# Decoder block on eight cores: block-diagonal keys of the second cross batch made by VectorE and GpSimd, with new stage orders

## The chip, the cores and the metric

One Trainium2 chip; the kernel runs on 8 cores, each with its own 4 of the 32 batch rows, and no core speaks to another. The metric is the device time in microseconds of the slowest core.

## The reference

A decoder block in float32. With `ln` a layer norm without weights, for each batch row of 256 tokens x 256 channels:

```python
x = x + attn(ln(x))              # self-attention
x = x + xattn(ln(x), ctx, ...)   # cross-attention on 120 context rows
x = x + ffn(ln(x))               # 8 experts, the 2 best of each token
```

The self-attention has 16 heads of 64 over 4 key groups, with rotary positions. An index branch scores each pair of tokens with 4 small heads and keeps the 64 best keys of each query; gates from the same input multiply the values and the output. The cross-attention, which the change touches, is

```python
q, k, v = heads(query @ wq + bq), heads(ctx @ wk + bk), heads(ctx @ wv + bv)   # 16 heads of 16
logits = q @ k.T / 4 + where(mask, 0, -1e9)
attn = softmax(logits) * group_prob
x = x + (attn @ v) @ wo + bo
```

(the mask is applied as `(mask - 1) * 1e9`). The router of the feed-forward part picks 2 of 4 groups of 2 experts, then 2 experts, and adds `w_e * (silu(x @ gate_e) * (x @ up_e)) @ down_e`.

## The kernel before

All matmuls that count are done in three products: each float32 operand is split into a high half ("h", rounded) and a low half ("l", the remainder), and h*h, h*l and l*h are added up in PSUM. So most tensors exist twice, and after an evacuation ScalarE writes the high half and VectorE or GpSimd subtracts to get the low one.

The work is cut into small stages, named by kind, batch row and indices: `c_l.1.0.0` is the stage `c_l` of batch row 1 with the arguments 0, 0. Two lists written out in the source, `SELF_ORDER` (713 stages) and `CROSS_ORDER` (503), give the order. Each engine walks the same list and issues its own share of each stage, so a list fixes the order in each engine's queue, and semaphores hold an instruction until its inputs are there or its buffer is free. An engine never overtakes: what stands behind a waiting instruction waits too. The PSUM banks are dealt out in turn, in the order of the list as well (class `Fills`): `fc` has 4 banks for the cross-attention, `ff` 4 for the feed-forward part.

`self_attention` runs the self-attention of all four batch rows and, towards its end, the first half of the cross-attention of row 0 (stages `x_...`) and the norm and queries of row 1 (`y_...`). Then `cross_and_feed` runs the rest. All engines meet between the two.

In the cross-attention the 16 heads have 16 channels each, so 8 heads lie in the 128 partitions of one key tile (index `c`, 0 or 1). To multiply the queries with the keys of 4 heads in one matmul, the keys are laid out block-diagonally: the tile `kbd` holds for each of 4 heads a copy of the 120 keys in which only this head's 16 channels are not zero. The stages of one batch row `k`:

- `c_kv.k`: TensorE projects keys and values of the context, VectorE adds the bias (`kf`, `vf`).
- `c_kb.k.c`: GpSimd splits key tile `c` into halves (`key_halves`, L1324 to L1332). SyncE waits for it and issues 8 DMAs, one per head, which copy the halves of the head's 16 channels into their place in `kbd` (L1374 to L1383). The zeros around them stay from batch row 0, whose blocks are made in the self part by a multiplication of the halves with a constant 0/1 pattern (`x_kb`, L275 to L283; `c` = 0 on VectorE, `c` = 1 on GpSimd).
- `c_l.k.f.t`: TensorE multiplies queries (half `f`, token tile `t`) with the blocks (L1960), two banks at a time. `c_s`: VectorE subtracts the row's maximum into `lm` and keeps it (L1764). `c_e`: ScalarE takes the exponentials and their sums (L1535). `c_p`: TensorE transposes them (L1972), VectorE multiplies with the group probabilities (L1782).
- `c_r`, `c_re`, `c_rb`: the reciprocal sums, spread by GpSimd, transposed by TensorE, copied by ScalarE. `c_o`: values (L1995). `c_ol`: VectorE scales them (L1795). `c_oh`: ScalarE and GpSimd split the result (L1554, L1450).
- `c_w.k`: the output projection (12 matmuls at the shared line L1908), evacuated by VectorE (L1804). `c_n2`: 14 small steps of the second norm on VectorE (L1614 and L1816 to L1820), `c_x2`: the normalised rows (L1636), `c_x3`: their transposes (L1920). `f_cp` copies the sum for later on ScalarE.
- `f_gt`, `f_g2`, `f_rt`: the router. `f_gu`, `f_gv`, `f_cb`, `f_h`, `f_hh`, `f_dn`: the experts. They start when `c_x3` is done, and the feed-forward part of row `k` is mixed with the cross-attention of row `k+1`.
- `c_ns`, `c_norm`, `c_xn`, `c_xt`, `c_q`: the first norm and the queries of a later row. `w_down`: the down projection's weights are split, 4 pieces on ScalarE and GpSimd (L1416). `c_xb`: GpSimd adds the output bias to the rows that `c_w` will need.

SyncE walks the list for its DMAs only: the contexts (`c_ct`), the masks (`c_ng`), the group probabilities (after the last `c_p` of a row), the key blocks and the stores. In the self part, the stages used below are `b_s` (logits), `b_e` (exponentials on ScalarE), `b_t` (transposes), `b_w0`, `b_w1a`, `b_w1b` (output projection) and `w_next` (ScalarE's copies of the weights of the second part, five pieces, L499). 

Of the kernel before, what the change touches and what calls it, by code (L numbers as in the profile page):

```python
# [135 lines left out]
def ordered(text):  # L136
# [15 lines left out]
    a_r0.0.4 w_split.0.8 a_r1.0.2 a_m0.0.5 a_si.0.1 b_qx.0.0 a_m1.0.3 a_r0.0.5 b_og.0.0 a_r1.0.3 a_m0.0.6 a_r0.0.6
    a_m1.0.4 a_r1.0.4 b_og.0.1 b_kx.0.0 w_split.0.9 a_m1.0.5 b_pj.0.1.1 a_m0.0.7 a_r0.0.7 a_r1.0.5 a_xn.1 b_og.0.2
    b_pj.0.2.0 b_s.0.0 a_m1.0.6 b_og.0.3 b_mk.0.0 a_r1.0.6 b_m.0.0.0 a_xt.1 b_m.0.0.1 a_m1.0.7 b_qx.0.1 b_e.0.0
    b_pj.0.2.1 b_kx.0.1 a_r1.0.7 a_vg.1.0 b_mk.0.1 b_n.0.0 b_s.0.1 b_m.0.1.0 b_m.0.1.1 a_iq.1 a_wt.1 a_ik.1 a_ns.2.0
    b_e.0.1 b_n.0.1 a_vg.1.1 b_m.0.2.0 b_pj.0.3.0 b_m.0.2.1 b_s.0.2 b_qx.0.2 b_kx.0.2 a_s0.1.0 b_t.0.0.0 b_m.0.3.0
# [2042 lines left out]
```

## Time and profile before

| | us |
|---|---|
| runs shown: median (lowest, highest) | 404.93 (404.4, 439.12) |
| the profiled execution | 404.69 |
| its span, slowest of 8 cores | 402.9 |
| spans of the cores | 400.3 to 402.9 |
| TensorE busy (share of the span) | 368.3 (91%) |
| VectorE busy | 345.5 (86%) |
| ScalarE busy | 266.8 (66%) |
| GpSimd busy | 210.8 (52%) |
| last instruction of the self part ends, first of the cross part starts | 248.4, 248.7 |

The span is the time from the first to the last instruction of a core; the time of an execution is 1.8 us longer here. All times of the trace count from the span's start, on the slowest core. In the profile PE is TensorE (PEld its weight loads), DVE VectorE, ACT ScalarE, POOL GpSimd, SPq SyncE's queue. Busy shares are averages over stages with different limits, and TensorE's matmuls last twice as long where the granted clock is at the lower of its two levels, 1.2 instead of 2.4 GHz (0.50 in the profile).

### The profile page before, as it was taken

Reading aid. Unit: us, or ns where it says so; the run is one execution under the profiler, and the core shown is the slowest. Engines: PE = TensorE matmul, PEld = TensorE weight load, DVE = VectorE, ACT = ScalarE, POOL = GpSimd, SP = SyncE. Lnnn points to the kernel's source line nnn. Section 1 sums busy time; section 2 is a strip of 40 time slices with the busy share of each in tenths; the row PEclk is TensorE's granted clock in tenths of the full one; section 3 lists DMA queues with packets and bytes.
Section 4 is the critical chain, followed back from the end, with each engine's and each line's share of the span. In section 5 each row is a group of like instructions: output and inputs, shape, how many; then the busy total and the mean of one; then the engine's idle time right before and its main releaser. Section 6 shows DMA issues by size and latency. Waiting matters only on the chain. (4 is left out here: it accounts for less than half of the span.)

```text
span 402.9 us, 9963 instructions; the slowest of 8 cores (400.3 to 402.9 us)
## 1 busy us (share of the span) xinstructions
PE 368.3 (91%) x3040; PEld 316.5 (79%) x3040; DVE 345.5 (86%) x1438; ACT 266.8 (66%) x872; POOL 210.8 (52%) x343
## 2 busy tenths in 40 slices
...
PEclk9979999999999999999999999967999999999999
...
DMA packets 10543, 14.11 MB, mean 35 GB/s; under 512 B 5020, under 2 KB 7932, under 8 KB 10364
## 3 DMA queue, kind: packets, MB, share of 16 engines
...
## 5 line engine op out<-in xcount | busy, mean ns | idle before, releaser
L459 POOL TENSOR_TENSOR s_sm<-s_sm,s_rinv 128x512 f32<-128x512 f32 x64 | 67.6, 1079 | 28.4 <-DVE s_rinv L925 28.3
L622 ACT ACTIVATE s_sm<-s_sm,s_nm 128x256 f32<-128x256 f32 x128 | 63.8, 505 | 6.2 <-DVE s_nm L916 6.1
L916 DVE CUSTOM_DVE_ANT_0 s_sm<-s_ps,s_mb 128x256 f32<-128x256 f32 x128 | 48.1, 419 | 6.9 <-PE s_ps L957 3.2
L1535 ACT ACTIVATE w_raw<-w_raw,nmx 128x120 f32<-128x120 f32 x112 | 42.9, 386 | 8.7 <-DVE nmx L1764 7.7
L1908 PE MATMUL x_ps<-x_x2th,wh 128*128 128x256 f32 (+1 forms) x136 | 40.7, 300 | 1.6 <-DVE x_x2tl L1643 1.5
L636 ACT ACTIVATE s_pt<-s_ps 128x512 f32<-128x512 f32 x64 | 36.8, 594 | 5.9 <-PE s_ps L1136 5.6
L1136 PE MATMUL s_ps<-idn,s_sm 128*128 128x128 f32 x256 | 38.0, 278 | 1.1 <-ACT s_pt L636 1.1
L1477 POOL TENSOR_TENSOR x_hrl<-x_hf,x_hrh 128x256 fp32r<-128x256 f32 x32 | 22.9, 735 | 30.7 <-ACT x_hrh L1591 30.1
L1908 PE MATMUL x_ps<-x_x2tl,wh 128*128 128x256 f32 (+1 forms) x136 | 38.5, 283 | 0.0
L1908 PE MATMUL x_ps<-x_x2th,wl 128*128 128x256 f32 (+1 forms) x136 | 38.5, 283 | 0.0
L957 PE MATMUL s_ps<-s_pt,s_va 128*64 128x256 f32 x256 | 34.0, 390 | 1.3 <-DVE s_nm L916 0.7
L1136 PEld LDWEIGHTS s_ps<-idn,s_sm 128*128 128x128 f32 x256 | 28.4, 141 | 8.0 <-issue 5.9
L957 PE MATMUL s_ps<-xnth,wh 128*128 128x256 f32 x96 | 30.4, 316 | 3.1 <-issue 1.7
L468 POOL TENSOR_TENSOR s_otl<-s_on,s_oth 128x256 fp32r<-128x256 f32 x32 | 23.4, 737 | 13.7 <-ACT s_oth L649 10.8
L957 PE MATMUL s_ps<-wh,xnth 128*128 128x384 f32 (+1 forms) x80 | 28.7, 358 | 1.2 <-DVE xntl L746 1.2
L957 PE MATMUL s_ps<-xnth,wl 128*128 128x256 f32 x96 | 28.8, 300 | 0.0
L957 PE MATMUL s_ps<-xntl,wh 128*128 128x256 f32 x96 | 28.7, 299 | 0.0
L1908 PEld LDWEIGHTS x_ps<-x_x2th,wh 128*128 128x128 f32 (+1 forms) x136 | 24.9, 183 | 4.2 <-DVE x_x2tl L1643 2.0
L451 POOL TENSOR_TENSOR s_rs<-front_f,s_t 128x320 f32<-128x320 f32 x32 | 28.0, 876 | 0.0
L854 DVE MAX8 s_top<-front_f 128x8 f32<-128x256 f32 x64 | 26.3, 420 | 0.4
L957 PE MATMUL s_ps<-wl,xnth 128*128 128x384 f32 (+1 forms) x80 | 26.2, 327 | 0.0
L957 PE MATMUL s_ps<-wh,xntl 128*128 128x384 f32 (+1 forms) x80 | 26.0, 326 | 0.0
...
## 6 DMA issues: line engine op xcount, KB each, us to landing
...
kbd<-front_r SPq DMA_DIRECT2D x48, 15.0 KB, 1.8
```

What stands on the lines that cost most here:

```text
L451: nc.gpsimd.tensor_tensor(rs[:, g % 2, t, 0:ROT], t1[:, t, :], t2[:, t, :], ALU.add).then_inc(summed, 1)
L459: nc.gpsimd.tensor_tensor(two, two, rinv[:, u % DEEP, 2 * j:2 * j + 2].unsqueeze(2) .broadcast_to([P, 2, L]), ALU.mult).then_inc(pr_ready[ ...
L468: nc.gpsimd.tensor_tensor(to[1], on[:, u % 2, :, :], to[0].bitcast(F), ALU.subtract)\
L622: ins = nc.scalar.activation(sm[:, u % DEEP, h, :], sm[:, u % DEEP, h, :], ACT.Exp, bias=nm[:, u % DEEP, h:h + 1], scale=-1.0, accum_out=r ...
L636: fb.drained(nc.scalar.activation(pt[:, u % 2, :, j * 2 * P:(j + 1) * 2 * P], fb.bank(s)[:, :].rearrange("p (k n) -> p k n", k=T), ACT.Cop ...
L854: nc.vector.max(top8[:, t, :], score[:, t, :]).then_inc(topped[t], 1)
L916: ins = nc.vector.tensor_tensor_reduce(out=sm[:, u % DEEP, h, :], in0=fb.bank(s)[:, i * L:(i + 1) * L], in1=mb[:, t, :], scale=-SCALE, sca ...
L957: return nc.tensor.matmul(out, lhs, rhs, start=start, stop=stop)
L1136: ins = nc.tensor.transpose(fb.bank(s)[:, o:o + P], sm[:, u % DEEP, 2 * j + i, c * P:(c + 1) * P], idn[:, :])
L1477: nc.gpsimd.tensor_tensor(hr["l"][:, e, :], hf[:, e % 4, :], hr["h"][:, e, :].bitcast(F), ALU.subtract)\
L1535: ins = nc.scalar.activation(lm[:, t, h, :], lm[:, t, h, :], ACT.Exp, bias=nmx[:, t, h:h + 1], scale=-1.0, accum_out=sm[:, t, h:h + 1])
L1908: ins = nc.tensor.matmul(out, lhs(a, c), rhs(b, c), start=(n == 0), stop=(n == last))
```

## The change

The blocks of batch row 1 are no longer copied by 16 DMAs. Two new stages, `c_kd.1.0` on VectorE and `c_kd.1.1` on GpSimd, multiply the key halves with the 0/1 pattern, two instructions of 128x480 each, as the self part does for row 0. They count on the semaphores `kbd_ready`, which stood at 1 after row 0. Rows 2 and 3 keep their DMAs, whose count now starts with row 2.

```diff
         def blocks_ready(eng, k, c):
-            eng.wait_ge(kbd_in[c], 16 * HPT * k)
+            if k == 1:
+                eng.wait_ge(both.kbd_ready[c], 2)
+            else:
+                eng.wait_ge(kbd_in[c], 16 * HPT * (k - 1))
+        def key_blocks(unit, c):
+            for half in "hl":
+                ins = unit.tensor_tensor(
+                    kbd[half][:, c, :, :], kr[half][:, c, :].bitcast(F).unsqueeze(1).broadcast_to([P, HC, LC]),
+                    cst[:, K_BD:K_BD + HC].unsqueeze(2).broadcast_to([P, HC, LC]), ALU.mult)
+            ins.then_inc(both.kbd_ready[c], 1)
 
         def key_halves(eng, unit, link, k, c):
             eng.wait_ge(kf_ready, k + 1)
-            if k > 1:
-                eng.wait_ge(kbd_in[c], 16 * HPT * (k - 1))
+            if k == 2:
+                eng.wait_ge(both.kbd_ready[c], 2)
+            elif k > 2:
+                eng.wait_ge(kbd_in[c], 16 * HPT * (k - 2))
             ...
         # SyncE
                 elif kind == "c_kb":
-                    if k:
+                    if k > 1:
                         c, = a
                         sp.wait_ge(kr_done[c], k)
-                        if k > 1:
-                            fc.wait_full(sp, ("l", k - 1, (c + 1) * HPT // HC - 1, T - 1))
+                        fc.wait_full(sp, ("l", k - 1, (c + 1) * HPT // HC - 1, T - 1))
                         ...
         # GpSimd
+                elif kind == "c_kd":
+                    c, = a
+                    if c % 2:
+                        pool.wait_ge(kr_done[c], k)
+                        key_blocks(nc.gpsimd, c)
         # VectorE
+                elif kind == "c_kd":
+                    c, = a
+                    if c % 2 == 0:
+                        dve.wait_ge(kr_done[c], k)
+                        key_blocks(nc.vector, c)
```

Both lists are written anew. They hold the same stages as before (713, and 503 with the two new ones added). The start of `CROSS_ORDER`, up to the last logits of row 1:

```diff
 CROSS_ORDER = ordered("""
-    c_e.0.2.0 c_re.0.0 c_p.0.0.0 c_p.0.0.1 c_ns.2.0 c_r.0.0 c_e.0.2.1 c_p.0.1.0 c_p.0.1.1 c_ns.2.1 c_kv.1 c_v.0
-    c_e.0.3.0 c_xb.0 c_ct.1 c_kb.1.0 c_re.0.1 c_p.0.2.0 c_p.0.2.1 c_e.0.3.1 c_p.0.3.0 c_r.0.1 w_down.0.0 c_rb.0.0
-    c_p.0.3.1 c_ol.0.0 c_ns.2.2 c_o.0.0 c_oh.0.0 c_ol.0.1 c_rb.0.1 c_oh.0.1 c_kb.1.1 c_ng.1 c_o.0.1 c_w.0 c_s.1.0.0
-    c_n2.0.0 c_n2.0.1 c_n2.0.2 w_down.0.1 w_down.0.2 c_n2.0.3 c_xb.1 c_ns.2.3 c_e.1.0.0 f_cp.0 c_n2.0.4 c_v.1
-    c_norm.2 c_s.1.0.1 c_n2.0.5 c_n2.0.6 c_n2.0.7 c_n2.0.8 c_re.1.0 c_e.1.0.1 c_n2.0.9 c_l.1.0.0 c_n2.0.10 c_s.1.1.0
-    c_l.1.0.1 c_n2.0.11 c_n2.0.12 c_n2.0.13 c_ct.2 c_s.1.1.1 c_x2.0 c_ns.2.4 c_p.1.0.0 c_p.1.0.1 c_e.1.1.0 c_e.1.1.1
-    w_down.0.3 c_p.1.1.0 c_x3.0 c_s.1.2.0 c_l.1.1.0 c_xn.2 c_r.1.0 c_p.1.1.1 c_s.1.2.1 f_gt.0 c_s.1.3.0 c_l.1.1.1
+    c_re.0.0 c_ns.2.0 c_p.0.0.0 c_xb.0 c_p.0.0.1 c_e.0.2.0 c_e.0.2.1 c_v.0 c_r.0.0 c_e.0.3.0 c_p.0.1.0 c_kb.1.0
+    c_p.0.1.1 c_p.0.2.0 c_kv.1 c_e.0.3.1 c_ct.1 c_p.0.2.1 c_re.0.1 c_rb.0.0 c_r.0.1 c_p.0.3.0 c_p.0.3.1 c_kd.1.0
+    c_rb.0.1 c_ol.0.0 c_o.0.0 c_kb.1.1 c_ns.2.1 c_ol.0.1 w_down.0.0 c_ng.1 c_oh.0.0 c_o.0.1 c_l.1.0.0 c_oh.0.1
+    c_ns.2.2 c_ns.2.3 w_down.0.1 c_s.1.0.0 c_w.0 c_n2.0.0 f_cp.0 c_n2.0.1 c_v.1 c_kd.1.1 c_n2.0.2 c_s.1.0.1 c_n2.0.3
+    c_ns.2.4 c_e.1.0.0 c_n2.0.4 c_s.1.1.0 c_n2.0.5 c_ct.2 c_n2.0.6 c_s.1.1.1 c_n2.0.7 c_l.1.0.1 c_n2.0.8 c_n2.0.9
+    c_n2.0.10 c_e.1.0.1 c_n2.0.11 c_e.1.1.0 c_n2.0.12 c_n2.0.13 c_x2.0 c_p.1.0.0 c_p.1.0.1 c_p.1.1.0 c_e.1.1.1
+    w_down.0.2 c_x3.0 c_p.1.1.1 c_norm.2 c_s.1.2.0 c_l.1.1.0 f_gt.0 c_l.1.1.1 c_s.1.2.1 w_down.0.3 c_r.1.0 f_g2.0
```

In `SELF_ORDER` and in the rest of `CROSS_ORDER` stages change places by a few positions in both directions. The ones that are spoken of below, each as the order of one engine before and after:

```text
GpSimd   before: c_kb.2.0 c_oh.1.0 f_hh.0.1 ... f_hh.0.3 f_hh.0.4 f_hh.0.5 f_hh.0.6 f_hh.0.7 c_xb.2 c_kb.2.1
         after:  c_xb.1 c_kb.2.0 c_oh.1.0 f_hh.0.0 ... f_hh.0.3 c_kb.2.1 f_hh.0.4 f_hh.0.5 f_hh.0.6 f_hh.0.7
SyncE    before: c_ct.1 c_kb.1.0 c_p.0.3.1 c_kb.1.1 c_ng.1 c_ct.2 c_p.1.3.1 c_kb.2.0 c_ng.2 c_kb.2.1
         after:  c_ct.1 c_p.0.3.1 c_ng.1 c_ct.2 c_ng.2 c_kb.2.0 c_p.1.3.1 c_kb.2.1
ScalarE  before: b_e.3.2 b_t.3.0.0 b_kx.3.2 b_t.3.0.1 w_next.3.1 b_kx.3.3 w_next.3.2 b_t.3.1.0 b_t.3.1.1 b_e.3.3
         after:  b_e.3.2 b_kx.3.3 b_qx.3.2 x_xt.3 x_ct.3 w_next.3.1 w_next.3.2 b_e.3.3 b_t.3.1.0 b_t.3.1.1
TensorE  before: b_w0.2 b_kx.3.2 b_t.3.0.1 b_s.3.3 b_kx.3.3 b_w1a.2 b_t.3.1.0 b_t.3.1.1 b_w1b.2 x_xt.3
         after:  b_s.3.3 b_kx.3.3 b_qx.3.2 x_xt.3 b_o.3.0 b_w1a.2 b_s.3.4 b_t.3.1.0 b_w1b.2 b_t.3.1.1 b_w0.2
```

## Rows read from the trace of the kernel before

**Rows 1.** Part 2 of the page: TensorE's granted clock, 40 equal slices, in tenths.

```profile
PEclk9979999999999999999999999967999999999999
```

**Rows 2.** Busy times by stretch: length, engines' busy us (instructions), clock, DMA, GB/s.

```profile
258.00:272.00 14.00, 7.57 (x45) 5.47 (x38) 8.37 (x55) 7.58 (x31) 6.56 (x10) 0.72 0.13 34
...
272.00:282.00 10.00, 10.00 (x58) 7.62 (x58) 7.87 (x41) 4.62 (x21) 4.64 (x15) 0.71 0.05 12
...
282.00:312.00 30.00, 28.80 (x259) 26.45 (x256) 27.98 (x132) 17.94 (x71) 10.71 (x17) 1.00 0.07 19
```

**Rows 3.** Waits of TensorE: line, tile, releaser, us in total, times, longest us.

```profile
PE x_ps L1972 <- ACT w_raw L1535: 3.0, 2, 2.5
...
PE x_ps L1908 <- POOL x_oxl L1450: 1.8, 1, 1.8
...
PE x_ps L1960 <- DMA kbd<-front_r: 1.3, 2, 0.8
```

**Rows 4.** Timeline at the seam: start us, us, engine, line, operation, [idle before].

```profile
250.13 1.29 DVE L1782 TENSOR_TENSOR x_ptc<-x_ps,k 120x512 f32<-120x512 f32 x2 [1.74 <-PE x_ps L1972]
...
255.25 6.19 SPq L1383 DMA_DIRECT2D kbd<-front_r  x8
...
257.02 1.28 POOL L1416 TENSOR_TENSOR wl<-w_raw,wh 128x512 fp32r<-128x512 f32 x1
...
257.42 0.91 DVE L1619 TENSOR_SCALAR x_var<-mv 128x2 f32<-128x2 f32 x1
...
258.62 0.42 DVE L1795 TENSOR_TENSOR x_x2n_norm<-x_ps,x_x2n 128x256 f32<-128x256 f32 x1 [0.29 <-PE x_ps L1995]
...
260.35 0.39 PE L1908 MATMUL x_ps<-wh,x_oxh 128*128 128x256 f32 x1 [1.80 <-POOL x_oxl L1450]
...
262.11 4.99 SPq L1383 DMA_DIRECT2D kbd<-front_r  x8
...
262.98 2.06 PE L1960 MATMUL x_ps<-kbd,front_r 64*128 64x480 f32 x12
...
264.92 0.28 DVE L1764 CUSTOM_DVE_ANT_0 w_raw<-x_ps,x_neg 128x120 f32<-128x120 f32 x1 [1.14 <-PE x_ps L1960]
...
265.74 0.75 DVE L1614 BATCH_NORM_STATS2 x_stats<-x_x2n 128x6 f32<-128x256 f32 x2
...
265.86 0.40 ACT L1535 ACTIVATE w_raw<-w_raw,nmx 128x120 f32<-128x120 f32 x1 [5.32 <-DVE nmx L1764]
...
271.38 0.73 DVE L1636 TENSOR_SCALAR x_x2n_norm<-x_x2n,x_mv,x_rstd 128x256 f32<-128x256 f32 x2
...
272.77 1.06 PE L1920 MATMUL x_ps<-idn,x_x2n_norm 128*128 128x128 f32 x4
```

**Rows 5.** Part 6 of the page, block copies: KB each, median us to landing.

```profile
kbd<-front_r SPq DMA_DIRECT2D x48, 15.0 KB, 1.8
```

**Rows 6.** Chain that ended last: start us, us, engine, line, matmuls.

```profile
260.35 2.70 PE x_ps L1908 x12
...
298.07 1.43 PE x_ps L1908 x12
```

**Rows 7.** Line 281, blocks of batch 0: ns min/median/max, first and last start.

```profile
L281 DVE TENSOR_TENSOR kbd<-front_r,front_f x2: 655/656/656, 225.2 to 225.7; 128x480 fp32r<-128x480 f32 x2
...
L281 POOL TENSOR_TENSOR kbd<-front_r,front_f x2: 991/991/991, 232.4 to 233.3; 128x480 fp32r<-128x480 f32 x2
```

**Rows 8.** Timeline while VectorE multiplies the blocks of batch 0.

```profile
224.97 0.19 POOL L424 TENSOR_SCALAR s_nt<-s_nt 128x2 f32<-128x2 f32 x1
...
225.16 1.23 DVE L281 TENSOR_TENSOR kbd<-front_r,front_f 128x480 fp32r<-128x480 f32 x2
...
225.24 0.62 POOL L425 TENSOR_TENSOR rstd<-rstd,s_nt 128x2 f32<-128x2 f32 x1
```

**Rows 9.** Busy times by stretch, end of the self part.

```profile
214.00:218.00 4.00, 2.88 (x30) 2.46 (x32) 3.98 (x15) 4.00 (x13) 1.79 (x3) 1.00 0.00 0
```

**Rows 10.** Groups by line and shape (busy us, mean ns): ScalarE's weight copies.

```profile
L499 ACT ACTIVATE wh<-w_raw 128x1232 fp32r<-128x1232 f32 x5 | 6.2, 1230 | 0.0
```

More of the change, by code:

```diff
@@ L152 @@
[L152 to L156, printed above, removed]
@@ L1195 @@
-    f_rt.0.15 f_rt.0.16 f_gv.0.3 f_rt.0.17 c_re.1.1 f_rt.0.18 f_hh.0.0 f_rt.0.19 c_kv.2 f_h.0.0 c_ns.3.0 f_gv.0.4
-    c_p.1.3.0 c_p.1.3.1 c_ct.3 f_cb.0.0 c_kb.2.0 f_gu.0.5 f_cb.0.1 f_h.0.1 c_q.2.0 c_oh.1.0 f_h.0.2 f_gv.0.5
-    c_rb.1.1 c_ng.2 f_h.0.3 f_gu.0.6 f_hh.0.1 c_ol.1.1 c_ns.3.1 c_oh.1.1 c_ns.3.2 f_hh.0.2 c_ns.3.3 f_h.0.4 f_h.0.5
-    c_o.1.1 f_gv.0.6 f_cb.0.2 f_gu.0.7 f_h.0.6 f_hh.0.3 f_gv.0.7 f_cb.0.3 f_h.0.7 f_hh.0.4 f_hh.0.5 c_w.1 f_hh.0.6
-    c_n2.1.0 f_hh.0.7 c_n2.1.1 c_s.2.0.0 c_s.2.0.1 c_s.2.1.0 c_n2.1.2 c_xb.2 c_q.2.1 c_n2.1.3 c_l.2.0.0 c_s.2.1.1
@@ L1200 @@
-    c_n2.1.4 c_n2.1.5 c_l.2.0.1 c_n2.1.6 c_n2.1.7 c_n2.1.8 c_n2.1.9 c_n2.1.10 c_n2.1.11 c_e.2.0.0 c_kb.2.1 c_norm.3
-    c_n2.1.12 c_n2.1.13 c_x2.1 f_dn.0.0 c_e.2.0.1 f_dn.0.1 c_p.2.0.0 c_x3.1 c_p.2.0.1 c_ns.3.4 c_s.2.2.0 c_l.2.1.0
-    c_e.2.1.0 c_s.2.2.1 c_e.2.1.1 f_gt.1 c_l.2.1.1 c_s.2.3.0 f_gu.1.0 f_rt.1.0 f_rt.1.1 f_rt.1.2 f_rt.1.3 c_s.2.3.1
-    f_rt.1.4 c_xn.3 c_ng.3 f_g2.1 c_e.2.2.0 f_gv.1.0 c_kv.3 c_e.2.2.1 c_p.2.1.0 c_p.2.1.1 f_rt.1.5 f_gu.1.1 c_v.2
-    f_cp.1 c_xt.3 f_rt.1.6 f_gv.1.1 f_gu.1.2 c_kb.3.0 f_rt.1.7 f_rt.1.8 f_rt.1.9 f_rt.1.10 f_gv.1.2 c_re.2.0
@@ new lines @@
+    f_rt.0.7 c_re.1.0 f_rt.0.8 f_gv.0.0 c_xn.2 f_rt.0.9 c_e.1.2.1 f_gu.0.1 f_rt.0.10 c_rb.1.0 c_kv.2 c_p.1.2.0
+    c_re.1.1 f_gu.0.2 f_rt.0.11 c_xb.1 c_e.1.3.0 f_rt.0.12 f_rt.0.13 c_o.1.0 f_gv.0.1 f_rt.0.14 c_kb.2.0 f_rt.0.15
+    c_ol.1.0 f_gu.0.3 f_rt.0.16 f_rt.0.17 c_e.1.3.1 c_p.1.2.1 f_rt.0.18 f_gv.0.2 c_r.1.1 f_rt.0.19 f_gv.0.3 c_xt.2
+    f_gu.0.4 f_gu.0.5 c_ns.3.0 f_cb.0.0 c_oh.1.0 c_p.1.3.0 f_h.0.0 c_rb.1.1 f_gv.0.4 c_p.1.3.1 f_gu.0.6 f_hh.0.0
+    f_h.0.1 f_gv.0.5 f_gv.0.6 c_q.2.0 f_cb.0.1 c_v.2 c_o.1.1 c_ns.3.1 c_ol.1.1 f_h.0.2 f_h.0.3 f_cb.0.2 f_hh.0.1
```

169 lines of the change are left out of this document (89 added, 80 removed).

## The prediction

> **What bounds the kernel now.** I read the slices of the span first: TensorE's granted clock falls below nine tenths in two places, the third slice (20 to 30 us) and slices 27 and 28 (262 to 282 us) [rows 1]. The first is the arrival of the weights, which the change leaves alone. The second lies right behind the seam between the two parts (the cross part starts at 248.5 us), where the two new stages go. Then the busy times by stretch [rows 2]: from 258 to 272 us TensorE works 7.57 of 14 us at a mean grant of 0.72, from 272 to 282 it works all 10 us but at 0.71, and from 282 to 312 it is busy 28.80 of 30 us at full clock. So after 282 us the kernel is a nearly unbroken row of matmuls, and what is gained ahead of that point moves the end one for one, as long as VectorE (27.98 of the same 30 us) moves along. That is why I look for the sum in 250 to 278 us.
>
> The list of waits names what TensorE lacks [rows 3]: 3.0 us for ScalarE's exponentials, 1.8 us for the low half of the attention output, and 1.3 us, in two pieces, for the block copies by DMA. The timeline shows the order [rows 4]. SyncE issues the eight copies of key half 0 from 255.25 us for 6.19 us; with 1.8 us to land [rows 5] they are there at about 263.2. TensorE therefore has nothing but the output projection `c_w.0` to turn to, waits 1.80 us for it, and starts it at 260.35 at half clock: its 12 matmuls take 2.70 us, where 12 later ones at full clock take 1.43 [rows 6]. The logits follow at 262.98, VectorE idles 1.14 us for them until 264.92, ScalarE's exponentials of batch 1 start at 265.86 after 5.32 us of nothing, the second norm is written from 271.38, and TensorE turns it (`c_x3.0`) at 272.77. From there on it is fed.
>
> **The change part by part.** The sum is made against the profiled run, 404.69 us for a span of 402.9; the median of the runs shown is 404.93, 0.24 above it.
>
> *A, the logits ahead of the projection.* With its blocks made by VectorE, `c_l.1.0.0` needs no copy and stands in front of `c_w.0`, inside the 1.80 us wait. VectorE then takes its maxima (`c_s.1.0.0`) while TensorE does `c_w.0`. Off VectorE's path to the norm go the 1.14 us of idleness and the stage itself, 264.92 to 265.74, 0.82 us: together 1.96. On ScalarE `f_cp.0` now stands ahead of `c_e.1.0.0` and waits for the evacuation of `c_w.0`, so the exponentials queued behind it start a little after that, still well ahead of the present 265.86. Bounds: 0 (the blocks are late) and -1.96; taken -1.96, because the wait into which the logits go is in the trace.
>
> *B, the clock during `c_w.0`.* Twelve such logits take 2.06 us and six are in front, so over half of the wait is filled. Bounds 0 and 1.43 - 2.70 = -1.27. I take -1.27: what is left of the wait is nearer to the pieces of the 1.3 us for copies, behind which the grant stays full [rows 1, 3], than to 1.80.
>
> *C, the later copies.* `c_kb.2.0` moves up on GpSimd (before `c_oh.1.0`) and on SyncE (past the fetch of the group probabilities, but behind the mask's); `c_kb.2.1` moves up on GpSimd past four `f_hh` and `c_xb.2`. The issues stay as many, so both waits of TensorE should go: -1.3; bounds 0 and -1.3. The `f_hh` that are now behind `c_kb.2.1` feed only the later matmuls of `f_dn.0.0`: 0 while `c_l.2.0.0` and `c_l.2.0.1` run ahead of it, else the time of the two halving operations.
>
> *D, the multiplication on VectorE.* `c_kd.1.0` is two instructions of 656 ns, 1.31 us [rows 7]. It stands in front of `c_ol.0.0`, on which `c_oh` and `c_w.0` hang, and it waits for `kr_done`: behind it on VectorE the whole queue waits for GpSimd's `c_kb.1.0`. The cover: between 257.42 and 258.62 VectorE does one 128x2 operation that lasts until GpSimd's 1.28 us piece ends, and idles 0.29 [rows 4]; that is 1.2 us with hardly any work. And `c_ns.2.0` moves into the 1.74 us in which VectorE waits for the first transposes [rows 4]. Taken 0; bounds 0 (added work gains nothing) and +1.31, with the cover gone.
>
> *E, GpSimd and VectorE in each other's way.* `c_kd.1.1` is 2 x 991 ns [rows 7] on GpSimd, behind `c_v.1`; TensorE reads that half only after `c_x3.0`, so its own time is hidden. But the two engines hold each other up: a 128x2 multiplication of GpSimd takes 0.62 us while VectorE multiplies the blocks of batch 0, another 0.19 just before [rows 8], and one of VectorE takes 0.91 until GpSimd's piece ends [rows 4]. Bounds 0 and all four new instructions on the path, 2 x 0.656 + 2 x 0.991 = +3.3. Taken +0.6, the mean of the two holds in the rows over 0.19 (0.43 and 0.72). The Trainium skill (SBUF — State Buffer, section SBUF: two separate sides) calls this an exclusive lock held for the whole instruction; by that alone each new instruction could cost its full length, the 3.3 us end.
>
> *F, SyncE's queue.* Sixteen issues, 6.19 and 4.99 us [rows 4], go, and the fetches behind them move up. Half 1's copies were there at 262.11 + 4.99 + 1.8 = 268.9 us, before TensorE wanted them after 272.77: hidden, 0. The key halves of batch 2 now wait for `kbd_ready` in place of a copy, long done: 0.
>
> *G, everything else that changes place.* No instruction is added or removed; in the self part VectorE and TensorE do the same sum of work, and stages swap places by a few us in both directions. In the cross part the other moves (`c_kv.2`, `c_kv.3`, `c_xb.1`, transposes against expert matmuls) reorder a TensorE that is fed anyway. Taken 0, with 2.2 us to either side, twice what TensorE loses in one bad stretch of the self part (214 to 218 us: 2.88 busy of 4) [rows 9].
>
> Sum: -1.96 - 1.27 - 1.3 + 0 + 0.6 + 0 + 0 = -3.9, so 404.69 - 3.9 = **400.8 us**. Its own range, by G one way and G and D the other, is 398.6 to 404.3.
>
> **The rivals.** *The clock holds through the whole seam.* The 10 us at 0.71 are 5.8 us at half; at full clock they shrink by 2.9: 397.9 us. For it: the biggest hole is filled. Against: between `c_l.1.0.1` and `c_x3.0` TensorE still lives from one group of exponentials to the next, and those waits, 3.0 us, are only shifted. Chance 0.2. The Trainium skill (TensorE: Matmul & The Clock Gate, section What's actually happening) has the clock throttled by default and released by activity, which by itself favours this case; the trace agrees in so far as the low grant comes with the waits [rows 2, 3], and then shows 10 us of unbroken work at 0.71, so release is not at once.
>
> *The mutual holds eat the gain.* A and C stay, B fails, E comes at its full 3.3: 404.69 - 1.96 - 1.3 + 3.3 = 404.7. For it: `c_kd.1.0`, the key halves of `c_kb.1.1` and the 1.28 us piece of the down weights meet at the same moment, ahead of `c_ol` and `c_oh`. Against: the largest hold in the rows is 0.72. Chance 0.2.
>
> *Slower: ScalarE starves the self part's end.* In the new order `w_next.3.1` and `w_next.3.2`, 1.23 us each [rows 10], stand back to back behind `x_xt.3` and `x_ct.3`, and ahead of `b_e.3.3`; a key evacuation stood between them before. ScalarE is full there already (4.00 of 4 us at 214 to 218, with TensorE down to 2.88) [rows 9]. If TensorE runs dry for the 2.46 us and its clock falls as at the seam, 2.9 more are lost: 404.69 - 3.9 + 2.5 + 2.9 = 406.2. It decides once the exponentials come later than the `b_s`, `b_w1a` and `b_t` in TensorE's queue last. Against: more projections (`b_w1a.2`, `b_w0.2`) now stand at that place. Chance 0.1.
>
> **How the numbers follow.** Forecast 0.45, the rivals 0.2, 0.2 and 0.1, and 0.05 for a self part that falls into place better or worse than G allows. About 2% is what a measurement of this kernel can tell from no change: 396.8 and 413.0 us. Faster 0.14 (half of the first rival, with G's spread around 397.9, and the good half of the rest), slower 0.06 (half of the third rival, with a second such stall, and a little of the rest), within 0.8. The range goes 1.4 us below the first rival and up to just short of the third: 396.5 to 406.
>
> **What would show it.** A: TensorE's first block logits of batch 1 before the projection, no block copies before batch 2, the norm written near 271.38 - 1.96 - 1.27 + 0.6 = 268.8. B: 12 projection matmuls in about 1.4 us. C: no wait of TensorE for copies. D, E: `c_ol.0.1` not after 258.7, and no 128x2 operation of VectorE near 0.9 us on the way to the norm. G: the self part ending within 2.2 us of 248.5. The forecast is wrong if `c_w.0` starts after 261.5, or if the self part's end moves by more than that.

## The result and the profile after

The changed kernel takes **401.93 us** (median of 5 executions, 401.13 to 402.87) against 404.93 before. The ratio is 0.9928, with a 95% interval of 0.9913 to 0.9942: 2.9 us faster (2.3 to 3.5), which is "within 2%". The forecast of 400.8 is 1.1 us below it, and the range holds it. The profiled execution took 401.13 us for a span of 398.8, against 404.69 and 402.9 before. Ratios and intervals use only executions in the faster of two states; the 439.12 us among the times before is one in the slower. Line numbers below are those of the kernel whose rows are shown; the new lines of the change shift the old ones.

The slices of the span again, TensorE's granted clock in tenths. One slice behind the seam is low where two were [rows 1]:

```profile
PEclk9978999999999999999999999997999999999999
```

The busy times by stretch answer [rows 2], and the list of TensorE's waits [rows 3]:

```profile
258.00:272.00 14.00, 8.63 (x66) 6.04 (x58) 12.47 (x64) 9.54 (x40) 8.08 (x10) 0.86 0.11 28
272.00:282.00 10.00, 10.00 (x72) 8.19 (x73) 7.82 (x55) 5.02 (x22) 4.28 (x15) 0.85 0.06 14
282.00:312.00 30.00, 29.93 (x260) 26.04 (x259) 27.73 (x130) 16.54 (x62) 12.78 (x30) 1.00 0.08 23
```

```profile
PE x_ps L1995 <- DVE nmx L1787: 3.3, 1, 3.3
...
PE x_ps L1931 <- POOL x_oxl L1468: 1.2, 1, 1.2
...
PE x_ps L1995 <- ACT w_raw L1553: 0.9, 1, 0.9
```

The grant is up from 0.72 and 0.71 to 0.86 and 0.85, TensorE is busy 29.93 of 30 us from 282 on, and no wait for block copies is left. The largest wait behind the seam is now another: 3.3 us for `nmx`, the maxima `c_s.1.1.0`, which free a bank; before, TensorE waited 1.6 us for them. The timeline of the seam shows the order that brings this about (start, length, engine, line):

```profile
249.06 0.53 POOL L1415 MEMSET x_vpad<- 128x512 f32 x1 [4.10 <-POOLq L215]
...
257.25 1.22 DVE L1330 TENSOR_TENSOR kbd<-front_r,front_f 128x480 fp32r<-128x480 f32 x2
...
258.17 1.45 POOL L1429 TENSOR_TENSOR wl<-w_raw,wh 128x512 fp32r<-128x512 f32 x1 [0.80 <-ACT wh L1513]
...
258.95 0.93 PE L1983 MATMUL x_ps<-kbd,front_r 64*128 64x480 f32 x6
259.08 0.42 DVE L1818 TENSOR_TENSOR x_x2n_norm<-x_ps,x_x2n 128x256 f32<-128x256 f32 x1
...
259.69 0.69 DVE L1637 TENSOR_SCALAR x_var<-mv 128x2 f32<-128x2 f32 x1
...
261.09 0.39 PE L1931 MATMUL x_ps<-wh,x_oxh 128*128 128x256 f32 x1 [1.22 <-POOL x_oxl L1468]
...
262.80 0.69 DVE L1827 TENSOR_TENSOR x_x2n<-x_ps,x_xb 128x512 f32<-128x512 f32 x1 [0.94 <-PE x_ps L1931]
...
266.89 1.28 PE L1995 MATMUL x_ps<-idn,w_raw 128*120 128x128 f32 x8 [3.28 <-DVE nmx L1787]
...
269.16 0.74 DVE L1654 TENSOR_SCALAR x_x2n_norm<-x_x2n,x_mv,x_rstd 128x256 f32<-128x256 f32 x2
...
269.95 1.11 PE L1943 MATMUL x_ps<-idn,x_x2n_norm 128*128 128x128 f32 x4
```

VectorE multiplies the blocks (L1330), TensorE has the six logits (L1983) done before it waits 1.22 us for the projection, and all of that projection runs at full clock. In the chain that ended last it is one row, 1.69 us where [rows 6] has 2.70:

```profile
261.09 1.69 PE x_ps L1931 x12
```

**The account.** The cross part begins with GpSimd's memset, and from there a kernel can be cut at five marks: TensorE's first matmul of `c_w.0`, VectorE's evacuation of it, the writing of batch 0's second norm, and TensorE's turning of that norm for batches 0 to 3 (`c_x3.0` to `c_x3.3`). The table has these stretches in us for every kernel that ran, on the slowest core of its profiled execution, and beside them the time as a ratio to the kernel before. A thousandth of the ratio is 0.4 us.

| kernel | ratio (95% interval) | start to `c_w.0` | to evacuation | to norm | to `c_x3.0` | to `c_x3.1` | to `c_x3.2` | to `c_x3.3` | sum |
|---|---|---|---|---|---|---|---|---|---|
| before | 1 | 11.67 | 2.74 | 8.29 | 1.39 | 37.44 | 37.28 | 29.40 | 128.21 |
| changed | 0.9928 (0.9913 to 0.9942) | 12.03 | 1.71 | 6.36 | 0.79 | 37.00 | 36.38 | 29.46 | 123.73 |
| e1 | 1.0019 (1.0004 to 1.0034) | 11.67 | 2.79 | 8.23 | 1.38 | 37.89 | 36.94 | 29.42 | 128.32 |
| e2 | 0.9894 (0.9878 to 0.9910) | 12.01 | 1.75 | 6.35 | 0.79 | 36.99 | 36.39 | 29.45 | 123.73 |
| e4 | 1.0006 (0.9994 to 1.0019) | 13.59 | 2.97 | 7.31 | 1.48 | 35.84 | 37.38 | 29.42 | 127.99 |
| e5 | 1.0020 (1.0009 to 1.0032) | 11.67 | 2.97 | 7.95 | 1.37 | 38.79 | 36.68 | 29.37 | 128.80 |
| e6 | 0.9997 (0.9980 to 1.0014) | 12.00 | 2.28 | 8.50 | 0.79 | 37.57 | 36.38 | 29.46 | 126.98 |
| e7 | 0.9927 (0.9915 to 0.9939) | 11.80 | 2.39 | 7.22 | 0.79 | 35.63 | 36.47 | 29.44 | 123.74 |
| e8 | 0.9908 (0.9894 to 0.9923) | 12.03 | 1.74 | 6.05 | 1.09 | 36.97 | 36.43 | 29.46 | 123.77 |
| e10 | 1.0063 (1.0048 to 1.0078) | 12.04 | 1.70 | 6.36 | 0.79 | 41.40 | 37.62 | 29.46 | 129.37 |
| e11 | 0.9954 (0.9941 to 0.9967) | 12.04 | 1.73 | 6.36 | 0.79 | 38.57 | 37.06 | 29.39 | 125.94 |
| e12 | 0.9992 (0.9979 to 1.0006) | 12.30 | 1.70 | 6.35 | 1.72 | 39.87 | 36.49 | 29.45 | 127.88 |
| e13 | 0.9945 (0.9932 to 0.9957) | 12.32 | 1.67 | 4.91 | 0.79 | 39.83 | 36.41 | 29.45 | 125.38 |
| e14 | 0.9902 (0.9886 to 0.9918) | 12.02 | 1.71 | 6.13 | 1.31 | 36.86 | 36.41 | 29.44 | 123.88 |

The first two rows give the account of the profiled execution: the start of the cross part +0.38, then +0.36, -1.03, -1.93 and -0.60 up to `c_x3.0` (-3.20), and -0.44, -0.90 and +0.06 behind it (-1.28). That is -4.10, the difference of the spans; 0.54 more lies outside the span, which leaves -3.56. The cores agree: `c_x3.0` comes 20.88 to 20.92 us after the start on all eight, where the kernel before had 22.56 to 24.09.

**What differs between the cores.** The time is set by the slowest core, and where the clock is concerned it is not the typical one. In the kernel before, the grant behind the seam is low for 10.2 us in all on four cores and for 13.7 on the other four, and three cores (1.71 to 1.79 us to the evacuation) run all or nearly all of `c_w.0` at full clock (read from stretches of 0.2 us). In the changed kernel it is low for 3.4 us on four cores and for 6.8 on the other four, in the same order of work; the stretch from `c_x3.0` to `c_x3.1` then takes 35.6 to 35.8 us on the former and 36.6 to 37.0 on the latter. The stretches up to `c_x3.0` agree to 0.04 us on all its cores. By medians over the eight cores the cross part starts 0.8 us later, `c_x3.0` comes 2.9 us sooner after that, and 2.0 are saved behind it. So in the table a difference of up to 1.4 us in the column of `c_x3.1` can be the clock of one core.

### The profile page after: what moved, and what is told of

Same layout as the page of the kernel before. It is cut to its first block and busy times, and to the rows that moved or that the text cites. A ratio compares the mean times of both kernels' runs of the same rounds, so it can differ in the third digit from the quotient of the medians.

```text
span 398.4 us, 9951 instructions; the slowest of 8 cores (396.7 to 398.8 us)
## 1 busy us (share of the span) xinstructions
PE 366.0 (92%) x3040; PEld 313.8 (79%) x3040; DVE 346.9 (87%) x1440; ACT 266.3 (67%) x872; POOL 214.1 (54%) x345
## 5 line engine op out<-in xcount | busy, mean ns | idle before, releaser
L458 POOL TENSOR_TENSOR s_sm<-s_sm,s_rinv 128x512 f32<-128x512 f32 x64 | 66.4, 1061 | 29.3 <-DVE s_rinv L924 29.3
L1135 PE MATMUL s_ps<-idn,s_sm 128*128 128x128 f32 x256 | 37.1, 278 | 0.9 <-POOL s_sm L458 0.9
L467 POOL TENSOR_TENSOR s_otl<-s_on,s_oth 128x256 fp32r<-128x256 f32 x32 | 24.8, 778 | 15.1 <-ACT s_oth L648 15.1
```

The lines of the kernel that those rows point to most:

```text
L458: nc.gpsimd.tensor_tensor(two, two, rinv[:, u % DEEP, 2 * j:2 * j + 2].unsqueeze(2) .broadcast_to([P, 2, L]), ALU.mult).then_inc(pr_ready[ ...
L467: nc.gpsimd.tensor_tensor(to[1], on[:, u % 2, :, :], to[0].bitcast(F), ALU.subtract)\
L1135: ins = nc.tensor.transpose(fb.bank(s)[:, o:o + P], sm[:, u % DEEP, 2 * j + i, c * P:(c + 1) * P], idn[:, :])
```

## The experiments

Each edit is one of order, in the kernel named (e4 also brings the two new stages into the kernel before); `kbd` is the tile of the blocks, `wl` that of the low halves of weights.

**The self order alone (e1) and the cross part alone (e2).**

```diff
 e1: the kernel before, but
-SELF_ORDER of before
+SELF_ORDER of the changed kernel
 e2: the changed kernel, but
-SELF_ORDER of the changed kernel
+SELF_ORDER of before
```

> The kernel before with one edit: the self part has the order of the changed kernel, the cross part and the block copies stay as they were. The forecast's theory (term G of its sum is 0): the start of the cross part moves by less than 0.5 us; the changed kernel's trace has GpSimd's first cross instruction 0.38 us later than before (249.06 against 248.68), so about 405.3 us, between 404.4 and 405.9. Rival theory (the new self order is what pays, the two new stages only ride along): 403 us or less, and the cross part starts 2 us sooner. Third (ScalarE starves the end of the self part): 406 us or more.

> The changed kernel with one edit: the self part has its old order back. So all of the cross part's change is there, and none of the self part's. The forecast's theory: the cross part carries the whole gain, so 401.5 us, 0.4 below the changed kernel because its self part ended 0.38 us later. Rival theory (the self order pays): 404 us or more. If both orders pay, this run and the one with the self order alone share the 3.0 us between them.

The self order alone costs 0.19% (0.04 to 0.34), 0.8 us. The cross part alone gains 1.06%, 4.3 us, and e2 is below the changed kernel: the two intervals just do not meet (0.9910, 0.9913). So the whole gain is the cross part's, and the new self order takes back 0.8 to 1.4 us of it. e2 has the lowest ratio here. In the traces the cross part starts 0.6 us later under the new self order: the medians over the eight cores average 249.1 us for the six kernels with the new order, 248.5 for the eight with the old one (248.7 to 249.4 and 248.1 to 248.8); the theory had under 0.5. Where in the self part this is lost stays open. TensorE does 1.5 us less from 20 to 40 us than before (13.08 against 14.56 busy) and makes up 1.2 from 200 to 240; which of the moved stages costs the rest was not tried.

**The blocks and the logits, with nothing else moved (e4).**

```diff
 the kernel before, with the two stages
+c_kd.1.0        ahead of c_ol.0.0
+c_kd.1.1        behind c_v.1
 ...
-c_o.0.1 c_w.0 c_s.1.0.0
+c_o.0.1 c_l.1.0.0 c_s.1.0.0 c_w.0
```

> The kernel before with its old orders, and in them only this: batch 1's blocks are multiplied out by VectorE (c_kd.1.0, ahead of c_ol.0.0) and GpSimd (c_kd.1.1, behind c_v.1) in place of their 16 copies, and the logits c_l.1.0.0 with their maxima c_s.1.0.0 stand ahead of the projection c_w.0. The block copies of batches 2 and 3 keep their old places. The forecast's theory: terms A, B and E of its sum, -1.96 - 1.27 + 0.6 = -2.6, so 402.3 us; the 12 projection matmuls take about 1.4 us instead of 2.70, the norm of batch 0 is written near 268.8 us, and TensorE still waits about 1.3 us for block copies later. Rival (the two engines hold each other, and that eats it): 404.5 us or more, with c_w.0 starting after 261.5 us. Rival (the rest of the cross order is needed for the gain): between 403.3 and 405, with the norm written before 270 but the time given back at a later wait.

No gain: 1.0006, and `c_w.0` starts at 263.37 us: the first rival. The timeline has the reason.

```profile
258.12 1.28 POOL L1430 TENSOR_TENSOR wl<-w_raw,wh 128x512 fp32r<-128x512 f32 x1
...
258.16 2.32 DVE L1331 TENSOR_TENSOR kbd<-front_r,front_f 128x480 fp32r<-128x480 f32 x2
...
263.37 0.58 PE L1932 MATMUL x_ps<-wh,x_oxh 128*128 128x256 f32 x1 [1.49 <-POOL x_oxl L1469]
```

In the old order GpSimd's piece of the down weights starts 0.04 us before VectorE's multiplication and holds it: two instructions take 2.32 us instead of 1.22. `c_ol.0.0` stands behind them, and `c_w.0` starts 1.92 us later than before on every core, counted from the start of the cross part; 1.10 us of this are the hold, the rest is left of the stage's own 1.22. On this core it also starts at half clock. The maxima leave the norm's way here too (7.31 against 8.29), but that only pays the debt. In the changed kernel the same two instructions come 0.92 us ahead of the piece, and `c_w.0` starts only 0.36 us later. That the place of the piece makes this difference is read from the two timelines; the old order with the piece moved was not run.

**The logits put back (e6).**

```diff
 the changed kernel
-c_o.0.1 c_l.1.0.0 ... c_s.1.0.0 c_w.0
+c_o.0.1 ... c_w.0 c_l.1.0.0 c_s.1.0.0
```

> The changed kernel with one edit in the cross order: the logits c_l.1.0.0 and their maxima c_s.1.0.0 stand behind the projection c_w.0 again; the blocks are still multiplied out by VectorE and GpSimd. It undoes terms A and B of the forecast's sum. The forecast's theory: TensorE waits 1.22 + 0.93 = 2.15 us ahead of c_w.0, takes 2.7 us for its 12 matmuls at half clock, and the maxima are back on VectorE's way to the norm: 401.9 + 1.96 + 1.27 = 405.1 us. Rival (A is worth little, since VectorE idles 0.94 us ahead of c_w.0's evacuation and the clock falls anyway 6 us later): within 0.8 us of 401.9.

The gain is gone: 0.9997, 2.8 us above the changed kernel. VectorE idles 2.30 us ahead of the evacuation, where it had 0.94, and the norm follows 8.50 us after it instead of 6.36:

```profile
262.26 0.39 PE L1931 MATMUL x_ps<-wh,x_oxh 128*128 128x256 f32 x1 [2.05 <-POOL x_oxl L1468]
...
264.54 0.69 DVE L1827 TENSOR_TENSOR x_x2n<-x_ps,x_xb 128x512 f32<-128x512 f32 x1 [2.30 <-PE x_ps L1931]
...
273.04 0.73 DVE L1654 TENSOR_SCALAR x_x2n_norm<-x_x2n,x_mv,x_rstd 128x256 f32<-128x256 f32 x2
```

So A is worth 2.14 us and what the clock gives in `c_w.0` 0.57 here, beside the forecast's 1.96 and 1.27. The two are not apart: on three cores of e6 `c_w.0` runs at full clock, and there the norm follows 7.8 us after the evacuation, which leaves 1.5 for A. And with A undone the clock is low for longer: for 10.2 or 13.7 us on every core of e6, where the changed kernel has 3.4 or 6.8.

**Batch 2's copies: moved up alone (e5), moved back (e10), and left back with the new seam (e11).**

```diff
 e5: the kernel before
+c_kv.2          behind c_rb.1.0   (was behind f_rt.0.19)
+c_kb.2.0        ahead of c_ol.1.0 (was behind f_cb.0.0)
+c_kb.2.1        ahead of c_w.1    (was behind c_e.2.0.0)
 e10: the changed kernel, c_kv.2 c_kb.2.0 c_kb.2.1 back:
+c_kv.2 behind f_rt.0.19, c_kb.2.0 behind f_hh.0.0, c_kb.2.1 behind f_hh.0.7
 e11: CROSS_ORDER
-order of before up to c_l.1.1.1
+order of the changed kernel up to c_l.1.1.1, then that of before; SELF_ORDER of before
```

> The kernel before with one edit, in the cross order: batch 2's key projection and its key halves stand further up (c_kv.2 behind c_rb.1.0, c_kb.2.0 ahead of c_ol.1.0, c_kb.2.1 ahead of c_w.1), as in the changed kernel, so the 16 copies of batch 2's blocks start sooner. Batch 1's blocks still come by copies. The forecast's theory (term C): both waits of TensorE for block copies go, 1.3 us in all, and the end comes 1.3 us sooner: 403.6 us. Rival (what stands behind those waits is late as well, VectorE above all, which is busy 27.98 of 30 us there): the waits for copies go, but the time stays within 0.4 us of 404.9. Rival (the moves themselves cost): 405.3 us or more.

> The changed kernel with one edit in the cross order: batch 2's key projection and key halves stand at their places of the kernel before (c_kv.2 behind f_rt.0.19, c_kb.2.0 behind f_hh.0.0, c_kb.2.1 behind f_hh.0.7), so that the 16 copies of batch 2's blocks start later. It undoes term C. The forecast's theory: TensorE waits for block copies again, 1.3 us in all, and the end comes as much later: 403.2 us. Rival (moving the copies alone gained nothing in the order of before, because VectorE's routing was late instead; what pays in the changed kernel is that order): the waits for copies come back, in part or whole, and the time stays within 0.5 us of 401.9.

> The cross order of the changed kernel up to the logits c_l.1.1.1, with its two new stages, and from there on the order of before; the self part in its order of before. So terms A, B, D and E are there with the whole order of the seam around them, C and every later move are not. Theory (the seam carries A and B, the later order carries C): the second norm's transposes c_x3.0 come 2.8 us earlier than before, TensorE still waits 1.3 us for copies, and the time is 3 us under before, 402 us, 1.2 above the run with the whole cross part. Rival (the seam's gain is given back at VectorE unless the later order is changed too, as the copies' gain was): 404 us or more.

e5 takes both waits for copies away and gains nothing: at 1.0020 it is 0.8 us slower than before, as the last rival of its expectation had it. Its timeline, then the same place of the kernel before:

```profile
283.72 0.59 DVE L1738 TENSOR_SCALAR front_f<-x_ps,front_f 128x120 f32<-128x120 f32 x2 [0.64 <-PE x_ps L1908]
...
292.57 0.17 DVE L1696 TENSOR_TENSOR x_cw<-x_cw,x_wr 128x16 f32<-128x16 f32 x1
...
292.80 0.65 PE L2046 MATMUL x_ps<-idn,x_cw 128*128 128x128 f32 x4 [1.62 <-DVE x_cw L1696]
```

```profile
291.21 0.17 DVE L1696 TENSOR_TENSOR x_cw<-x_cw,x_wr 128x16 f32<-128x16 f32 x1
291.39 0.59 DVE L1738 TENSOR_SCALAR front_f<-x_ps,front_f 128x120 f32<-128x120 f32 x2
...
291.69 0.60 PE L2046 MATMUL x_ps<-idn,x_cw 128*128 128x128 f32 x4
```

The key projection brings its evacuation with it (L1738 and L1740, 0.93 us, and 0.64 of waiting for TensorE). It now stands ahead of the routing in VectorE's queue; before, it came just behind the routing's last step (L1696). Before, TensorE took the expert weights `x_cw` 0.3 us after they were ready; in e5 they come 20.4 us after `c_x3.0` instead of 18.4, and TensorE waits 1.62 us for them in place of 1.3 for copies. In the changed kernel the evacuation is early too, but the pair of expert products `f_gv.0.3` and the halves of `c_xt.2` have moved behind the routing's end on VectorE, and the group `f_gu.0.5` ahead of the weights' matmuls on TensorE: the weights come 18.9 us after `c_x3.0`, and nothing waits. e10 shows the opposite end: with the later order of the changed kernel TensorE reaches batch 2's logits sooner, and copies at their old place cost it 4.2 us of waiting, and 5.5 us of time (1.0063 against 0.9928).

```profile
PE x_ps L1983 <- DMA kbd<-front_r: 4.2, 2, 2.6
```

Neither theory had that size. e11 keeps 3.17 of the 3.20 us up to `c_x3.0`, then loses 0.9 again (38.57 and 37.06 against 37.44 and 37.28): TensorE waits 1.4 us for copies and 0.6 for the weights. It ends between its theory (402 us) and its rival (404). So the seam without the later order is worth 0.46%, 1.9 us; the later order is worth 2.4 on top of it (0.9954 to 0.9894), though moving the copies alone is worth nothing. Which of its moves carry this was not tried one by one.

**The piece of the down weights moved away (e7).**

```diff
 the changed kernel
-c_ol.0.1 w_down.0.0 ... c_oh.0.1 c_ns.2.2 c_ns.2.3 w_down.0.1 c_s.1.0.0
+c_ol.0.1 ... c_oh.0.1 w_down.0.0 w_down.0.1 c_s.1.0.0 c_ns.2.2 c_ns.2.3
```

> The changed kernel with one edit in the cross order: the first piece of the down weights (w_down.0.0) stands behind c_oh.0.1, and the norm statistics c_ns.2.2 and c_ns.2.3 behind c_s.1.0.0. It takes away the 1.45 us piece of GpSimd that the low halves of the attention output stand behind (term E). Theory (holds and queue together cost what the trace shows at this place): GpSimd starts c_oh.0.0 at about 259.3 instead of 259.58 and ends c_oh.0.1 near 260.7 instead of 261.03, so c_w.0 starts 0.3 us sooner and the time is 401.6. Rival (the hold is the larger part of E: without the piece, VectorE's c_ol.0.1 and the 128x2 operations, 0.69 and 0.65 us, go at their own length): 401.0 or less. Rival (the piece then holds VectorE behind c_w.0 instead, on the way to the norm): 402.3 or more.

The time is that of the changed kernel (0.9927), by two effects that cancel on the slowest core.

```profile
261.86 2.55 POOL L1429 TENSOR_TENSOR wl<-w_raw,wh 128x512 fp32r<-128x512 f32 x2
...
262.25 0.94 DVE L1637 TENSOR_SCALAR x_var<-mv 128x2 f32<-128x2 f32 x1
...
263.22 1.22 DVE L1639 TENSOR_SCALAR x_nt<-x_var 128x2 int32<-128x2 int32 x1
...
264.35 0.68 DVE L1827 TENSOR_TENSOR x_x2n<-x_ps,x_xb 128x512 f32<-128x512 f32 x1
```

The two pieces of GpSimd now hold two 128x2 operations for 0.94 and 1.22 us right ahead of the evacuation: the last rival of the expectation. `c_x3.0` comes 1.31 us later. But TensorE then has full clock again from 272.2 us (a grant of 0.99 from 272 to 282, where the changed kernel has 0.85), and `c_x3.1` follows after 35.63 us instead of 37.00. All eight cores of e7 have 35.6 us there; of the changed kernel four have 35.6 to 35.8, and its slowest core is one of the others.

**The seam filled further (e8, e12, e13, e14).**

```diff
 e8: the changed kernel
+c_s.1.1.0 directly behind c_s.1.0.0
 e12: SELF_ORDER of before; the changed kernel's cross order, with
+c_l.1.0.0 c_l.1.0.1 c_oh.0.1 w_down.0.0 c_s.1.0.0 c_s.1.0.1 c_s.1.1.0 c_w.0 c_e.1.0.0 c_e.1.0.1 f_cp.0
+c_x2.0 c_ns.2.2 c_ns.2.3 c_ns.2.4 w_down.0.1
 e13: e12 with
+c_x3.0 c_ct.2 w_down.0.1 w_down.0.2
 e14: e2 with
+c_s.1.0.0 c_s.1.1.0 c_w.0
+c_e.1.0.0 f_cp.0
```

> The changed kernel with one edit in the cross order: the maxima c_s.1.1.0 stand directly behind c_s.1.0.0, in the 0.94 us in which VectorE waits for c_w.0, instead of behind c_s.1.0.1. TensorE's longest wait of the seam, 3.28 us ahead of c_p.1.0.0, ends with this stage, since it frees the bank. Theory (VectorE's queue sets the norm): the norm is written 0.8 us sooner (0.82 us of maxima leave its way), TensorE's wait for the bank becomes a shorter one for the exponentials, and the time is 0.8 us under the changed kernel, 401.1. Rival (the clock decides: it stays at half for some 8 us whatever the wait is): the norm comes sooner, TensorE is the later one, and the time stays within 0.3 us of 401.9. Rival (the first of the forecast's, the clock holds through the seam): 399.5 or less.

> A version that goes on where the change points: the self order of before (0.8 to 1.4 us better in the runs so far), the cross order of the changed kernel, and in it c_l.1.0.1 also ahead of c_w.0, the maxima c_s.1.0.0, c_s.1.0.1 and c_s.1.1.0 ahead of VectorE's evacuation of c_w.0, the exponentials c_e.1.0.0 and c_e.1.0.1 ahead of f_cp.0 on ScalarE, w_down.0.0 behind c_oh.0.1, and c_ns.2.2 to c_ns.2.4 with w_down.0.1 behind c_x2.0. Theory (logits into TensorE's wait, maxima into VectorE's, exponentials into ScalarE's 3.04 us: the norm's way loses two stages of maxima, 1.64 us): the second norm's transposes come 1.6 us sooner than in the changed kernel, counted from the start of the cross part, and the time is 1.6 below the run with the whole cross part, 399.4 us. Rival (the clock stays at half for as long as before, because TensorE has less work left between c_w.0 and the norm): within 0.5 us of 401. Rival (the maxima and the exponentials run into GpSimd's pieces): 401.5 or more.

> The run with the filled seam, with one thing mended: there two pieces of GpSimd (the down weights w_down.0.1 and w_down.0.2, 1.26 us each) held a 128x2 operation of the second norm for 1.23 us and the writing of the norm for 1.66 us, where such operations take 0.16 and 0.73. Now both pieces, and the halves of batch 2's context (c_ct.2), stand behind c_x3.0 on ScalarE and GpSimd. Theory (the holds were the price): the norm's way shrinks by 1.07 + 0.93 + 0.38 us, the second norm's transposes come 19.7 us after the start of the cross part (22.07 in that run, 20.9 in the changed kernel), and the time falls by 2.4 us at least, to 402.8 or less. If TensorE's clock also comes back sooner than in that run, where it stayed at half from 272 to 282 us, 399.5. Rival (the clock decides, not the norm): the transposes come sooner and the time stays above 403.5.

> The self order of before and the cross order of the changed kernel with two edits: c_s.1.1.0 directly behind c_s.1.0.0 (in VectorE's 0.94 us of idleness), and f_cp.0 behind c_e.1.0.0 (the exponentials go into ScalarE's 3.04 us of idleness instead of waiting behind f_cp.0 for c_w.0). Theory (ScalarE sets TensorE's last wait ahead of the second norm's transposes, 0.86 us in the changed kernel): all later exponentials come 0.8 us sooner, the transposes come 20.1 us after the start of the cross part instead of 20.9, and the time is 0.8 under the run with the whole cross part, 400.2 us. Rival (the clock stays at half as long as it did): within 0.4 us of 401.0.

e8's ratio, 0.9908, overlaps the changed kernel's. Its norm is written 0.3 us sooner, not 0.8, and `c_x3.0` comes at the same 20.9 us, because TensorE stands in `c_p.1.1.0`, which waits for ScalarE. The sums agree to 0.04 us, so nothing in the trace answers to a gain.

e12 missed by 5 us. GpSimd's pieces came where the norm is worked out, and `c_x3.0` is 1.2 us later than in e2 on every core:

```profile
267.02 1.26 POOL L1430 TENSOR_TENSOR wl<-w_raw,wh 128x512 fp32r<-128x512 f32 x1 [1.32 <-ACT wh L1514]
267.08 1.23 DVE L1842 TENSOR_TENSOR x_nt<-x_nt,x_var 128x2 f32<-128x2 f32 x1
...
269.05 1.26 POOL L1430 TENSOR_TENSOR wl<-w_raw,wh 128x512 fp32r<-128x512 f32 x1 [0.77 <-ACT wh L1514]
269.12 1.66 DVE L1655 TENSOR_SCALAR x_x2n_norm<-x_x2n,x_mv,x_rstd 128x256 f32<-128x256 f32 x2
```

Another 2.9 us of the difference to e2 lie between `c_x3.0` and `c_x3.1` on this core (39.87 against 36.99), where the cores of e12 differ by 3.2 us (36.67 to 39.87); the grant is low there for 6.8 to 13.7 us, and longest on the two slowest.

e13 moves the pieces behind `c_x3.0`, and the norm comes as computed: `c_x3.0` at 19.69 us, 1.2 sooner than in e2. Yet the end is later than e2's (0.9945 against 0.9894). The stretches of e13, then those of e2:

```profile
258.00:272.00 14.00, 9.60 (x62) 6.32 (x50) 12.72 (x64) 10.07 (x40) 6.78 (x9) 0.77 0.06 15
272.00:282.00 10.00, 10.00 (x59) 8.47 (x58) 7.08 (x54) 4.85 (x22) 5.37 (x16) 0.64 0.12 28
```

```profile
258.00:272.00 14.00, 8.66 (x68) 6.06 (x60) 12.45 (x65) 9.76 (x40) 7.83 (x10) 0.87 0.12 28
272.00:282.00 10.00, 10.00 (x71) 8.11 (x71) 7.82 (x54) 5.02 (x22) 4.52 (x15) 0.84 0.06 15
```

The grant fell near 265.6 us and came back near 279.2; in e2 it was low from 268.4 to 275.2 (read from stretches of 1 us). TensorE works all 10 us from 272 to 282 in both, but issues 59 matmuls instead of 71. That is 2.84 us more from `c_x3.0` to `c_x3.1`, against 1.21 won before. So the theory has the holds right, and the time did fall, by 1.9 us against e12 instead of 2.4; but on the slowest core the clock took back twice what the norm won against e2, which is the rival's mechanism. By medians over the cores it is 2.3 us back for 1.2 won.

e14's transposes came 0.3 us later, not 0.8 sooner. ScalarE's earlier row pulled `c_ct.2` forward, whose GpSimd piece met the norm's 128x2 operation (0.72 us, 0.17 alone), and the exponentials behind then waited 1.70 us for maxima:

```profile
265.40 0.72 DVE L1638 TENSOR_SCALAR x_var<-x_mv 128x2 f32<-128x2 f32 x1
265.40 0.69 POOL L1456 TENSOR_TENSOR front_r<-front_f,front_r 128x240 fp32r<-128x240 f32 x1
...
266.95 0.39 ACT L1554 ACTIVATE w_raw<-w_raw,nmx 128x120 f32<-128x120 f32 x1 [1.70 <-DVE nmx L1788]
```

Its time, 0.9902, is e2's within the intervals. None of the four beats e2; the intervals of e8 and e14 overlap with its own.

## Why the prediction was right, and where it was not

**A held.** The way from the evacuation to the norm shrank by 1.93 us; the sum had 1.96. The norm was written at 269.16 us, 268.8 forecast, with the cross part starting 0.38 later. e6 takes A back and loses 2.14. That the blocks must come without copies for this was not run apart; by the prediction's own estimate of 263.2 us for the copies, the logits could not have stood ahead of `c_w.0` with them. Not in the sum were 0.60 us from the norm to `c_x3.0`: before, TensorE was in a group of transposes at half clock that had waited for ScalarE when the norm was ready; now it was free.

**B held, a little smaller:** 1.03 us instead of 1.27, with the first matmul of `c_w.0` and the evacuation's start in it. It is a gain on the cores that had the low clock in `c_w.0` before, the slowest among them; on three of the eight there was next to nothing to gain.

**D and E came to +0.36 us together,** at `c_w.0`, where the sum had 0 and +0.6; `c_ol.0.1` stands 10.02 us after the start, 9.94 before [rows 4], and at 259.08 us misses the sign of 258.7 mostly by the later start. That D costs nothing is a matter of place, as e4 shows: with the same two stages in the old order they cost 1.92 us, more than D's bound of 1.31, because E's hold fell on D's instructions. The second rival, the mutual holds, is thus a true mechanism, and in the old order it eats the gain. That e4's 1.0006 is also the time of that rival's sum (404.7) is chance: e4 has no C, and 1.92 us at `c_w.0` in place of 3.3. In the changed kernel two 128x2 operations are still held (0.69 and 0.65 us), but ahead of `c_s.1.0.0`, behind which VectorE idles 0.94 us. The Trainium skill (SBUF — State Buffer, section SBUF: two separate sides) has the shared port pair locked for the whole instruction by whichever engine starts first. The traces agree: in e12 an operation of 0.16 us takes 1.23 beside a piece of 1.26 that started 0.06 us sooner. What that costs was decided by who stood behind it.

**C: the size held, the step did not.** Behind `c_x3.0` 1.28 us were saved, and the sum had 1.3. The two waits for copies of the kernel before lie on either side of `c_x3.1`, where 0.44 and 0.90 us went:

```profile
302.52 1.56 PE L1960 MATMUL x_ps<-kbd,front_r 64*128 64x480 f32 x12 [0.45 <-DMA kbd<-front_r]
...
312.06 0.92 PE L1960 MATMUL x_ps<-kbd,front_r 64*128 64x480 f32 x6 [0.81 <-DMA kbd<-front_r]
```

The clock has no part in it on these two cores: behind `c_x3.0` the grant stays low for 4.9 us before and for 5.1 after. But the step said that earlier copies save it, and moved alone they save nothing (e5). What failed is the sentence under G that the other moves of the cross part, `c_kv.2` among them, are worth 0 because TensorE is fed anyway. `c_kv.2` brings VectorE 1.57 us (0.64 + 0.93) ahead of the routing, on a queue that the prediction had named as nearly full (27.98 of 30 us) and then did not follow. Only in the later order of the changed kernel does the saving arrive (the orders suggest why: the matmuls that need the routing stand further back there); undoing the copies in it costs 5.5 us, not 1.3.

**F held.** TensorE waited for no copy of batch 1, and nothing followed from the 16 issues that went.

**G, the self order, was 0 and is +0.8 to +1.4 us,** within its 2.2, about the 1.1 by which the forecast was too low. In part the total came near by luck: the 0.60 us that no term had stands against it. The third rival did not happen: TensorE is busy 8.49 of 10 us from 240 to 250 (8.58 before), and the cross part starts 0.4 us later, not 5.

**The first rival,** the clock through the whole seam, did not happen either, though the low grant is down from 13.7 us to 6.8 on the slowest core. It is still low from 268.2 to 275.0 us; before, it was low twice, from about 260.6 to 264.1 and from 267.5 to 277.7. The reason that the prediction gave against it, that the waits for exponentials are only shifted, is what the list of waits shows, with a bank as the larger one. What fell away lies ahead of `c_x3.0`, where TensorE mostly waits; B is the part of it that the account shows apart. The Trainium skill (TensorE: Matmul & The Clock Gate, section What's actually happening) has activity release the clock; e13, with 10.00 of 10 us busy at 0.64, agrees with the prediction's reading that release is not at once.
